# Channel attention and the second layer's weight splits rearranged in a hybrid image kernel

## The diff under test

Channel attention: the batch-norm scales are computed for all channels in one go, `spread` arrives first on ScalarE's queue, and the pointwise weights come as 32x32 blocks in a tensor of their own, so that VectorE folds and turns them early and the pointwise products of the input run ahead of the queries. The queries of both images lie in PSUM with one line of zeros between them, so that a tap is one instruction for both. Four of the second image's eight value taps are scaled by ScalarE and added by GpSimd. The scores come out turned; ScalarE scales them by the key norms, and a product with a diagonal of temperatures turns them back. The numbers of empty products change. The transformer takes over the splits of the second layer's weights, its banks are dealt out anew, and the order of work and of waits on each engine differs.

```diff
-WARM = 8, 2, 4, 4, 7, 11, 2, 1
+WARM = 12, 2, 2, 4, 7, 11, 2, 1
+Q_PITCH = N + WW
+Q_LINES = U * HH + 1
+SHARED_TAPS = 4
+V_AHEAD = 1, 2, 3
 # sync
-            sp.dma_start(m.spread[:, :], a["spread"]).then_inc(s_spread, 16)
+            sp.dma_start(m.pointwise[:, :], a["pointwise"]).then_inc(s_pwin, 16)
 # gpsimd
             zero_windows(0)
-            zero_windows(1)
+            pool.wait_ge(s_spread, 16)
+            link(pool.tensor_scalar(m.scales[:, 0, :], m.all_vars, 1e-5, 0.0, ALU.add, ALU.add))
+            link(pool.tensor_tensor(m.scales[:, 1, :], m.scales[:, 0, :], m.power[:, 0:QUADS + 3], ALU.pow))
+            pool.tensor_tensor(m.scales[:, 2, :], m.scales[:, 1, :], m.all_gains, ALU.mult).then_inc(s_bn, 1)
             pool.wait_ge(s_dev, VAR)
             pool.tensor_tensor(gn[:, 3, :], gn[:, 2, :], m.power[0:C, 0:U], ALU.pow).then_inc(s_grs, 1)
...
+            zero_windows(1)
...
-            fold(pool, 1, 0, len(TAPS)).then_inc(s_vtaps, 1)
+            pool.tensor_tensor(temps[:, :], m.ident[0:C, 0:C], m.temp.to_broadcast([C, C]), ALU.mult).then_inc(s_temps, 1)
+            pool.wait_ge(s_vctr, 1)
+            for i, n in enumerate(range(len(TAPS) - SHARED_TAPS, len(TAPS))):
...
+                pool.tensor_tensor(inner, inner, more, ALU.add).then_inc(s_shared, 1)
 # tensor
-            keep_warm(nc, m, 7, WARM[2])
+            keep_warm(nc, m, 6, WARM[2])
+            pe.wait_ge(s_pwTk, 1)
+            for b in range(U):
+                nc.tensor.matmul(ps[:, PW_BANK[b], 0:N], pwT[:, :], m.x[:, b, :], start=True, stop=False)
             queries()
...
             for b in range(U):
                 for t in range(TPI):
-                    ins = nc.tensor.matmul(ps[0:C, 5, C * b:C * (b + 1)], qT[:, TPI * b + t, :], kT[:, TPI * b + t, :],
+                    ins = nc.tensor.matmul(ps[0:C, T_BANK[b], 0:C], kT[:, TPI * b + t, :], qT[:, TPI * b + t, :],
                                            start=(t == 0), stop=(t == TPI - 1))
-            ins.then_inc(s_pe, 1)
+                ins.then_inc(s_pe, 1)
+            folded_taps(1, V_BANK, V_AHEAD[1], V_AHEAD[2], slice(0, 1))
+            pe.wait_ge(s_temps, 1)
+            for b in range(U):
+                pe.wait_ge(s_sck, b + 1)
+                nc.tensor.matmul(ps[0:C, T_BANK[b], P:P + C], raw[:, b, :], temps[:, :], start=True, stop=True).then_inc(s_pe, 1)
+            folded_taps(1, V_BANK, V_AHEAD[2], len(TAPS) - U, slice(0, 1))
             pe.wait_ge(s_wpk, 1)
-            nc.tensor.matmul(ps[:, PW_BANK[1], 0:N], pwT[:, :], m.x[:, 1, :], start=True, stop=False)
-            pe.wait_ge(s_kd, U)
-            nc.tensor.matmul(ps[0:C, 0, 0:U * C], ones[:, :], kd[:, :, :].rearrange("c b k -> c (b k)"),
-                             start=True, stop=True).then_inc(s_pe, 1)
-            nc.tensor.matmul(ps[:, PW_BANK[0], 0:N], pwT[:, :], m.x[:, 0, :], start=True, stop=False)
-            folded_taps(1, 2, 2, len(TAPS), slice(0, 1)).then_inc(s_pe, 1)
 # vector
+            dve.wait_ge(s_rows[1], 16)
+            fold(nc.vector, 1, 0, len(TAPS)).then_inc(s_vtaps, 1)
...
-            for b in range(U):
-                nc.vector.tensor_scalar(kd[:, b, :], m.ident[0:C, 0:C], rn[:, 1, b:b + 1], m.temp, ALU.mult, ALU.mult).then_inc(s_kd, 1)
...
-                if b:
-                    v_taps(7, 9)
 # large_convolution: gone from here
-            nc.scalar.copy(second.w1_high[:, :], second.w1[:, :]).then_inc(m.s_high, 1)
-            nc.scalar.copy(second.qk_high[:, :, :, :], second.qk).then_inc(m.s_high, 1)
-            nc.vector.tensor_scalar(second.qk[:, 0, :, :], second.qk[:, 0, :, :], float(D) ** -0.5, None, ALU.mult).then_inc(m.s_scaled, 1)
-            nc.vector.tensor_tensor(second.w1_low[:, :], second.w1[:, :], second.w1_high[:, :], ALU.subtract).then_inc(m.s_low, 1)
 # transformer, tensor
-            pe.wait_ge(m.s_low, 2 * LAYERS)
+            pe.wait_ge(m.s_low, 2)
...
+            keep_warm(nc, m, 0, 3)
+            scores(0, 0)
             pair_of_high(1, 0)
-            scores(0, 0)
...
-            keep_warm(nc, m, 2, 2)
             turn_maxima(0)
+            keep_warm(nc, m, 1, 4)
...
-            keep_warm(nc, m, 0, 1)
 # transformer, scalar
+            second_w1_high(0)
+            second_qk_high()
             keep_attention(0)
...
+            second_w1_high(1)
             high_part(1, 0)
 # transformer, vector
             set_tokens(1)
+            scale_second_queries()
+            apply_norm(0, 0)
...
+            keep_out(0)
+            second_w1_low(0)
             add_attention(0)
...
+            second_w1_low(1)
             out_normed(2)
```

More of the change, by code:

```diff
@@ L53 @@
 TOK_BANK = 3, 6
-WARM = 8, 2, 4, 4, 7, 11, 2, 1
+WARM = 12, 2, 2, 4, 7, 11, 2, 1
 FILL = 4, 3
 K_FIRST = 3
+Q_PITCH = N + WW
+Q_LINES = U * HH + 1
+SHARED_TAPS = 4
+V_AHEAD = 1, 2, 3
 FIRST = {"groups": C, "q": C, "kv": 2 * C, "qtaps": 9, "vtaps": 9, "temp": 1}
-CA_PRODUCTS = ["means", "variances", "q", "v_1", "k", "pwT", "q_turned",
-               "k_turned", "proj", "scores", "k_scales", "v_0", "attnproj_0", "attnproj_1", "pointwise_0", "pointwise_1"]
+CA_PRODUCTS = ["means", "variances", "q", "v_1", "k", "q_turned",
+               "k_turned", "proj", "scores_0", "scores_1", "turned_0", "turned_1", "attnproj_0", "attnproj_1", "v_0",
+               "pointwise_1", "pointwise_0"]
 VECTORS = ['L1_conv_pw_v', 'L1_conv_dwk_v', 'L1_conv_dw1_v', 'L1_conv_pw_g', 'L1_conv_dwk_g', 'L1_conv_dw1_g',
@@ L67 @@
 V_VAR, V_G, V_B, V_M, V_DW1 = 0, 3, 6, 9, 12
-SPREAD = {"pw": C, "place": C, "vec": len(VECTORS)}
+SPREAD = {"pw_var": QUADS, "vars": 3, "pw_gain": QUADS, "gains": 3, "vec": len(VECTORS)}
+POINTWISE = {"pw": P, "place": P}
 CONST = {"ident": P, "diag": P, "later": P, "heads": C, "before": TPI * E * E, "low": 2, "proj": C}
@@ L134, in buffers @@
     m.spread = sb("spread", [P, total(SPREAD)])
+    m.pointwise = sb("pointwise_in", [C, total(POINTWISE)])
+    m.minus = sb("minus_ones", [C + 1, H])
     m.masks = sb("masks", [P, 3 * P], BF16)
@@ L146, in buffers @@
     m.w_proj = m.const[0:C, k["proj"]]
-    m.w_pw = m.spread[:, s["pw"]]
-    m.place = m.spread[:, s["place"]]
+    w = columns(POINTWISE)
+    m.w_pw, m.place = (m.pointwise[:, w[n]] for n in POINTWISE)
     m.vec = m.spread[:, s["vec"]]
+    m.all_vars, m.all_gains = m.spread[:, 0:QUADS + 3], m.spread[:, QUADS + 3:2 * (QUADS + 3)]
     m.ident = m.const[:, k["ident"]]
@@ L208, in channel_attention @@
     ps = m.ps
-    s_x, s_first, s_const, s_spread = (sem(f"in_{n}") for n in ("x", "first", "const", "spread"))
+    s_x, s_first, s_const, s_spread, s_pwin = (sem(f"in_{n}") for n in ("x", "first", "const", "spread", "pointwise"))
     s_rows = [sem(f"in_taps_{t}") for t in "kv"]
@@ L212, in channel_attention @@
     m.s_w2 = sem("in_w2")
-    s_masks, s_ktaps, s_vtaps = (sem(n) for n in ("masks", "folded_key_taps", "folded_value_taps"))
+    s_masks, s_ktaps, s_vtaps, s_temps = (sem(n) for n in ("masks", "folded_key_taps", "folded_value_taps", "temperatures"))
     s_pe, PE = sem("ca_products"), {name: i + 1 for i, name in enumerate(CA_PRODUCTS)}
-    s_bnr, s_bn, s_fold, s_pwTk, s_wpk = (sem(f"fold_{n}") for n in (
-        "rstd", "bn", "pointwise", "turned_kept", "proj_kept"))
+    s_bn, s_pwTk, s_wpk = (sem(f"fold_{n}") for n in (
+        "bn", "turned", "proj_kept"))
     s_ag, s_dev, s_grs, s_xn = (sem(f"gn_{n}") for n in ("moments", "deviations_var_shift", "rstd", "normed"))
@@ L229, in channel_attention @@
     m.s_win = sem("windows")
+    m.s_qk2_scaled, m.s_qk2_high, m.s_qk2_low, m.s_w12_high, m.s_w12_low = (
+        sem(f"second_{n}") for n in ("query_weights_scaled", "qk_high", "qk_low", "w1_high", "w1_low"))
     m.s_high, m.s_low, m.s_scaled = sem("weights_high"), sem("weights_low"), sem("query_weights_scaled")
@@ L244, in channel_attention @@
         xn = sb("ca_xn", [C, U, N])
-        qk = sb("ca_qk", [C, 2, U, N])
+        qp = sb("ca_q", [C, Q_LINES * WW])
+        kk = sb("ca_k", [C, U, N])
+        vp1 = sb("ca_v_point", [C, 1, N])
+        temps = sb("ca_temperatures", [C, C])
+        part = sb("ca_v_parts", [C, SHARED_TAPS, N])
         vk = sb("ca_v", [C, U, N])
@@ L262, in image, with q_image @@
             return ap.rearrange("c b (y x) -> c b y x", x=WW)
+        def q_image(b):
+            return qp[:, Q_PITCH * b:Q_PITCH * b + N]
         def window(dy, dx):
@@ L320, in gpsimd @@
             pool.wait_ge(s_first, 16)
-            pool.wait_ge(s_rows[1], 16)
-            fold(pool, 1, 0, len(TAPS)).then_inc(s_vtaps, 1)
[L323 to L330, removed]
+            pool.wait_ge(s_const, 16)
+            pool.tensor_tensor(temps[:, :], m.ident[0:C, 0:C], m.temp.to_broadcast([C, C]), ALU.mult).then_inc(s_temps, 1)
+            pool.wait_ge(s_vctr, 1)
+            for i, n in enumerate(range(len(TAPS) - SHARED_TAPS, len(TAPS))):
+                y0, y1, x0, x1 = window(*TAPS[n])
+                inner = vk[:, 1, :].rearrange("c (y x) -> c y x", x=WW)[:, y0:y1, x0:x1]
```

(161 more changed lines are left out.)

281 lines of the change are left out of this document (135 added, 146 removed), and 6 rows, old and new, of the table HIDDEN.

## What the kernel has to compute

```python
def L0(x):                       # channel attention, 8 heads of 12 channels
    qkv = einsum('bchw,oc->bohw', x, w_qkv)
    qkv = depthwise_3x3(qkv, w_dw)
    q, k, v = split(qkv)         # per head: (d, hw)
    q, k = l2norm(q), l2norm(k)
    attn = softmax((q @ k.T) * temperature)
    return einsum('bchw,oc->bohw', attn @ v, w_proj)

x = x + L0(group_norm(x))
x = L1(x)                        # y = bn(pw_w @ x) + x; gelu(bn(dw13x13(y)) + bn(y * dw1_w))
t = tokens(x)
t = t + attention(ln(t)); t = t + experts(ln(t))   # layer 1: diagonal masked, temperature
t = t + attention(ln(t)); t = t + experts(ln(t))   # layer 2: causal
```

## Baseline

| | before |
|---|---|
| time, median of 3 runs | 139.78 us (139.41 to 140.74) |
| profiled execution | time 140.7 us, span 138.8 us (core 5) |
| spans of cores 0 to 3 | 135.8, 135.1, 134.7, 135.5 us |
| spans of cores 4 to 7 | 137.4, 138.8, 137.2, 135.3 us |
| granted clock, core 4 / others | 0.975 / 0.995 to 1.000 |
| busy, share of the span (core 5) | PE 92%, DVE 68%, ACT 53%, POOL 38% |
| chain that ended last, by engine | PE 67%, DVE 14%, ACT 8%, DMA 3%, issue 3%, POOL 3% |

### Profiler output for the unedited kernel

How to read it: one execution, slowest core, us unless ns; L and a number is a source line. 1 busy time by engine, 2 the same in 40 slices (tenths; PEclk the granted TensorE clock), 3 DMA queues, 4 the chain that set the end, 5 groups by cost and what they waited for, 6 DMA issues and landing times.

```text
span 138.8 us, 3141 instructions; the slowest of 8 cores (134.7 to 138.8 us)
## 1 busy us (share of the span) xinstructions
PE 127.4 (92%) x1236; PEld 94.8 (68%) x1236; DVE 94.2 (68%) x282; ACT 73.6 (53%) x150; POOL 53.1 (38%) x80
## 2 busy tenths in 40 slices
PE   6599998997978999999899999999999999999991
PEld 2144345863953577556579999979586778899991
DVE  6445973786988579986477667978667974367432
ACT  3014425143936285676956626926877396936530
POOL 8559952105662400000207817640202046522660
PEclk9999999999999999999999999999999999999999
DMA  4999999900000000000000000000000000001001
GB/s 92 237 293 288 195 198 212 271 38 5 5 5 0 5 2 0 0 0 5 2 0 5 0 0 2 0 5 0 0 0 5 0 0 5 0 0 28 0 5 31
DMA packets 2515, 6.73 MB, mean 48 GB/s; under 512 B 1090, under 2 KB 1314, under 8 KB 2372
## 3 DMA queue, kind: packets, MB, share of 16 engines
q1 hardware_dynamic: 2388, 6.37, 19.1%
q10 hardware_dynamic: 112, 0.15, 0.4%
HBM read 6.33 MB, written 0.20 MB: 47 GB/s over the span
## 4 chain that ended last, share of the span: by engine, by line
PE 67%; DVE 14%; ACT 8%; DMA 3%; issue 3%; POOL 3%; DVEq 0%; ACTq 0%; POOLq 0%
PE ps L1013 15%; PE ps L996 8%; PE ps L364 7%; PE ps L652 4%; PE ps L1001 4%; DMA x<-in_x 3%; PE ps L938 3%; PE ps L890 3%; PE ps L915 3%; DVE tr_max L1460 3%; PE ps L951 2%; PE ps L942 2%; ACT tr_pT L1244 2%; PE ps L919 2%; ACT tr_hidden L1270 1%
## 5 line engine op out<-in xcount | busy, mean ns | idle before, releaser
L1270 ACT ACTIVATE tr_hidden<-ps,in 128x256 f32<-128x256 f32 x48 | 19.8, 474 | 14.6 <-PE ps L1001 9.4
L1013 PE MATMUL ps<-in,tr_hidden 128*128 128x96 f32 x192 | 23.5, 273 | 0.0
L1013 PEld LDWEIGHTS ps<-in,tr_hidden 128*128 128x128 f32 x192 | 22.8, 192 | 0.1
L833 POOL TENSOR_SCALAR tr_var<-tr_mv 128x2 f32<-128x2 f32 x8 | 1.9, 233 | 43.4 <-DVE tr_mv L1408 43.4
L198 PE MATMUL ps<-zeros 128*128 128x512 bf16 x50 | 15.6, 448 | 1.2 <-DVE zeros L473 1.2
L996 PE MATMUL ps<-tr_x_high,w_high 96*128 96x256 f32 x48 | 15.5, 324 | 0.0
L1555 DVE SCALAR_TENSOR_TENSOR tok<-ps,tr_gates,tok 128x96 f32<-128x96 f32 x32 | 8.6, 312 | 7.8 <-PE ps L1013 7.4
L1001 PE MATMUL ps<-tr_x_low,w_high 96*128 96x256 f32 x48 | 13.8, 287 | 0.0
L1460 DVE TENSOR_REDUCE tr_max<-ps 128x4 f32<-128x1024 f32 (+2 forms) x12 | 12.8, 1086 | 1.2 <-PE ps L919 1.1
L364 PE MATMUL ps<-ca_xn,ca_taps 96*96 96x450 f32 (+5 forms) x36 | 13.5, 526 | 0.0
L996 PE MATMUL ps<-tr_x_high,w_low 96*128 96x256 f32 x48 | 13.5, 281 | 0.0
(11 more groups left out here) (204 smaller groups left out, 263.2 us busy)
## 6 DMA issues: line engine op xcount, KB each, us to landing
in<-in_in SPq DMA_DIRECT2D x2, 774.0 KB, 13.5
windows<-in_windows SPq DMA_DIRECT2D x8, 168.0 KB, 10.7
w<-in_w SPq DMA_DIRECT2D x2, 576.0 KB, 11.2
in<-in_in SPq DMA_DIRECT2D x2, 327.8 KB
ca_taps_spread<-in_taps_k SPq DMA_DIRECT2D x1, 324.0 KB, 4.8
ca_taps_spread<-in_taps_v SPq DMA_DIRECT2D x1, 324.0 KB, 6.4
const<-in_const SPq DMA_DIRECT2D x1, 305.0 KB, 6.8
x<-in_x SPq DMA_DIRECT2D x1, 192.0 KB, 4.4
```

The costliest lines, as they stand in the source:

```text
L1013: ins = nc.tensor.matmul(ps[:, RES[n][e], C * t:C * (t + 1)], hid[:, (E * n + e) % HIDS, c, P * t:P * (t + 1)], m.layers[l].w2[:, HC * e + ...
L1270: nc.scalar.activation(hid[:, (E * n + step // HC) % HIDS, step % HC, :], hidden_slot(n, step), ACT.Gelu, bias=m.layers[l].b1[:, step:step ...
```

## A guess before measuring

The prediction took the slowest core's chain through channel attention as the bound, with key taps at TensorE's lower clock on some cores. 139.8 - 2.3 - 2.2 + 0.3 = 135.6 us, range 133.2 to 138.2.

## On the chip

Run time went up by 1.8%.

| | before | after |
|---|---|---|
| time, median | 139.62 us (139.41 to 140.74, 4 runs) | 141.88 us (141.27 to 143.12, 4 runs) |
| ratio after to before, 95% interval | | 1.018 (1.012 to 1.023) |
| profiled execution: time, span of the slowest core | 140.7, 138.8 us (core 5) | 141.4, 139.6 us (core 5) |
| spans of cores 0 to 3 | 135.8, 135.1, 134.7, 135.5 | 135.6, 137.0, 136.4, 139.1 |
| spans of cores 4 to 7 | 137.4, 138.8, 137.2, 135.3 | 136.5, 139.6, 138.8, 136.3 |

A forecast was written before the change was run, and what follows sets the result against it.

The forecast's parts named there:

- the sum: Whole kernel: 139.8 less 2.3 in the front, less 2.2 behind the key taps, plus 0.3 in the transformer: 135.6 us.
- The clock step: Channel attention's front: twelve empty products, then input products, close the idle gap before the group means; 2.3 us saved, slowest core.
- the forecast's own rival: Front: twelve empty products at the low clock overrun the group means, clock rises no earlier; 139.5 us, within 1% 0.12.
- 2.2 us were forecast: Behind the key taps: key-scale multiplies, two pointwise products and late value taps leave the path, two small products join; 2.2 saved.
- the 0.70 us given for the two pointwise products: Behind the key taps: removing the two pointwise products in the way was counted at 0.70 us.
- 0.3 us of loss: Transformer: second layer's splits on engines partly on the chain, query scaling and four more empty products; 0.3 us lost.
- The forecast's strongest way to no gain: Front and early transformer: clock rises no earlier, VectorE pays for moved splits and fixed waits; 139.5 us, within 1% 0.12.

The follow-up runs named there:

- halved empties: Changed kernel with both GpSimd waits, each of the first twelve empty products split into two of 256 columns: 135.07 us (one execution); without the waits 139.13 us.

## Review

### Why the prediction was wrong

The change was predicted to bring 139.8 us down to 135.6 and made it 141.9, 1.8% slower than the 139.6 measured beside it. Two things decided it, and neither was in the sum: work of GpSimd that holds up VectorE, and pauses of TensorE for blocks of its instructions.

**The main cause: GpSimd's work now lies under VectorE's normalizations, and VectorE stands still until it ends.** The second zeroing of the windows (2.34 us) moved from the start of the kernel to just behind the power of the group norm, where VectorE normalizes image 1: 2.25 us instead of 0.42, on all eight cores (2.21 on one). GpSimd's split of the second layer's query and key weights (1.82 us), moved out of the convolution, lies under a normalization of the transformer: 2.06 us instead of 0.57. With GpSimd made to wait until each normalization is done ("both waits" below), and nothing else changed, both are back at 0.41 and 0.57 us and the time fell from 141.88 to 138.82 us. With the wait at the zeroing alone it was 140.19 us. With nothing but the zeroing moved behind the group norm's power, the old kernel went from 139.6 to 142.8 us. The Trainium skill, "SBUF — State Buffer", Who interferes with whom, says that VectorE's two-port modes and GpSimd share a port pair that is locked for the whole instruction, and counts `tensor_scalar` among the operations that can take it; the traces agree, 2.25 us beside a zeroing of 2.34 us and 0.42 us without. By the same section a VectorE instruction with two inputs in SBUF is held up by GpSimd work that reads SBUF, and not by work that only writes it; the multiplies of two tensors that fold the taps lay under the next zeroing and kept their length (2.08 us for 864 plus 864 columns, 1.11 us for 864 before), which agrees.

**The clock step held its mechanism and missed its condition.** The forecast was that twelve empty products in place of eight, with the input products behind them, would bring all cores to the key taps at TensorE's higher level, worth 2.3 us. The stall at the zeroing opened a pause of 1.6 us ahead of the queries, and behind it the granted clock of core 1 was 0.84, 0.50 and 0.81 in the three stretches of 2 us from 11 to 17 us (1.00 with both waits). So the key product was kept at 20.3 to 21.2 us on seven cores, later than the 17.9 to 18.7 of the better five cores before. With both waits the key taps took 7.26 us on all eight cores, as they had on the five better ones, and the product was kept at 17.1 to 19.2 us, where it had been 17.9 to 22.1: 2.9 us less on the slowest core, about the gain forecast. Against that the changed kernel lost 3.3 us at this point on core 1: 1.6 is the pause behind the stall, and 1.7 that the key taps took 8.96 us instead of 7.26. The twelve empty products also overran the group means a little, as the forecast's own rival had it: image 1's normalization starts 0.3 us later on core 1.

**The second cause: TensorE's instructions come in blocks, and the convolution uses a block up faster than the next arrives.** The forecast took for granted that a start earlier by some microseconds ends everything earlier by as much. A product here is two instructions. The convolution pauses every 127 products, with two waits between them 256 records of TensorE, if the next block isn't there: in all nine traces its 100 pauses end 1.2 to 1.6 us after a 16 KB packet that the profile calls "instruction" has landed. Behind a pause the next block was there 3.4 to 4.3 us after the block before it, and 127 products take 2.07 us. Before the change every core paused once (1.0 to 1.8 us); after it three of eight paused twice, 2.9 to 3.5 us together, and they were the slowest. With both waits, core 1 began the convolution 3.3 us earlier and ended it only 0.3 us earlier. Twenty-four TensorE instructions more at the very start moved the boundaries by 12 products, and the second pause went from all cores: 139.13 us in the changed kernel as it stands, 135.07 us (one execution) with both waits as well. In "Advanced Engine Details and Errata", ISA Cache, the Trainium skill gives lines of 16 KB, which it equates with 256 instructions; the 256 records between the pauses agree with that. A boundary at the 107th product cost up to 2.7 us, and one at the 95th nothing: with both waits and the halved empties the block's packet began at 25.9 to 27.3 us, with both waits alone at 28.8 to 32.1. What sets that moment is open; that the block before is entered earlier was only argued. The pauses don't need bulk transfers: with none under way from 22 us five cores still paused twice, though three no longer did, so a part in it isn't ruled out.

**Behind the key taps the sum was nearly right.** 2.2 us were forecast from the shorter path between the key product and the turned rows; it went from 10.4 to 8.5 us on every core, 1.9 saved. One reading in it was off: the 0.70 us given for the two pointwise products is the first of them alone, as a float32 product is two instructions.

**The transformer's new order and splits cost nothing by themselves.** 0.3 us of loss had been forecast. From the end of the convolution to the end of core 1 it was 97.7 us before, 98.8 after, and 97.6 with both waits: the whole loss, 1.1 us, is the stall under GpSimd's split. The forecast's strongest way to no gain was a clock that rises no earlier and a VectorE burdened with the splits. A low clock came, but it had risen and fell again behind the pause (on core 1 the records give 1.00 from 5.5 us and 0.50 from 12.4), and the burden did not.

The step that failed: the sum put GpSimd's moved work, the second zeroing and the split of the query and key weights, at nothing, without a reason, and it measured 3.1 us alone. Beside it the clock step, for which 2.3 us of gain were set on the slowest core, gave 0.9 there (key product kept at 21.2 for 22.1 us) and a loss of 1.1 to 2.8 on the five cores that had been better, and the 0.3 us of loss in the transformer was 1.1. A second term was missing too, the wait for instruction blocks, 2.75 us with the stalls left in. That the sum's 135.6 us is near what the kernel does once both are gone (135.07) is in part luck: with both waits alone the kernel was only 0.8% below the kernel before, and the last 3.7 us came from a move of block boundaries that no part of the sum had foreseen.

On core 1, in us ("both waits": GpSimd waits for the two normalizations; "done": VectorE takes the convolution's result up):

| | before | after | both waits | both waits, empties halved |
|---|---|---|---|---|
| image 1's normalization starts | 8.1 | 8.4 | 8.4 | 8.9 |
| key product kept | 18.3 | 21.1 | 17.8 | 18.2 |
| rows turned from | 28.7 | 29.6 | 26.3 | 26.8 |
| convolution starts | 31.0 | 31.8 | 28.5 | 29.0 |
| convolution done | 37.4 | 38.2 | 37.8 | 35.6 |
| end | 135.1 | 137.0 | 135.4 | 133.2 |

### What to carry to other kernels

Before moving work onto an idle GpSimd, look at what VectorE does in the same microseconds: here a float32 SBUF-to-SBUF `tensor_scalar` beside a zeroing grew from 0.42 to 2.25 us, and one wait that keeps the two apart brought it back. Where a stage is made of very short TensorE instructions, look for gaps called "issue" at an equal distance in instructions and for the 16 KB "instruction" packets ahead of them: here an earlier start by 3.3 us bought 0.3, and a shift by 24 instructions was worth 2.75 us. Look at all cores, since the slowest ones had one pause more than the others.

### What the hardware showed beyond that

- A 1.8 us stall on VectorE in the front cost the old kernel 3.2 us: behind the pause that it opened TensorE's key taps took 7.8 to 9.0 us on all cores, 7.3 on five cores without it.
- A stretch without a clock record is shown as 1.00. Before the change, the empty products of 512 columns followed each other every 0.43 us in the first 5 us on cores 2 and 5 alike; the first clock record, 1.00, stands at 5.1 us on core 2 and at 17.0 us on core 5, and until then core 5's key taps ran at half the pace of core 2's. The pace of like instructions tells the level there.
- With the bulk transfers idle, the packet of an instruction block still took 0.9 to 1.4 us, and TensorE went on 1.2 to 1.6 us after it had landed.
